# A graph-network layer with float32 products: raw weights landed in the low parts' memory, four places for the input rows, the first stage run over all tiles before the second

### What does this kernel compute?

```python
xn = _layernorm(x, axis=-1)
# in the graph layer, for each of 8 relations r:
mean = segment_sum(xn[src] * mask, dst) / max(cnt, 1)
out = out + mean @ weight[r]          # weight[r] is 1024x1024
...
x = x + gnn(xn) + mix(xn)             # mix: xn @ Wq, xn @ Wk, xn @ Wv, xn @ Wg, then @ Wo
x = x + ffn(_layernorm(x))            # W_i, W_c, W_o
```

### What was edited?

The raw weight granules, which had five places of their own in turn, are loaded into the memory of `Wlo`, where the subtraction then works in place. The input rows `xr` and `xnb` have four places, not two. The units of the first stage come first, units 0 to 9, one tile each, then those of the second, 10 to 19. So a new tile is normalised and transposed in each of the first units (`LN_AT`, `TURN_AT`). The loads of a stage's weights stand in units 0 to 3 of the stage ahead, after the last product that reads the memory, and the splits in its units 2, 4, 6 and 8. The low parts of granules 2 and 3 are made by GpSimd. The first loads stand in the order x0, four granules, x1 to x3, four granules, and the edges behind them.

```diff
+XS = 4
+POOL_LO = (2, 3)
-UNIT = [(s, t) for t in range(T) for s in range(2)]
+UNIT = [(s, t) for s in range(2) for t in range(T)]
+LN_AT = {t - 2: t for t in range(2, T)}
+TURN_AT = {t - 1: t for t in range(1, T)}
...
-        Wraw = put("Wraw", [128, 2, 2, H])
+        Wraw = at(top[0] - 8 * K * H, "Wraw", [128, 2, K, H])
-        xr = at(M, "xr", [128, 2, D])
-        xnb = at(M + 8192, "xnb", [128, 2, D])
-        wx_at = M + 16384
-        wx = at(wx_at, "wx", [128, 3, 2, H])
+        xr = at(M, "xr", [128, XS, D])
+        xnb = at(M + 16384, "xnb", [128, XS, D])
...
+        def load_beside(q):
+            s, i = UNIT[q]
+            n = GRAN * (s + 1) + i
+            return range(n, n + 1) if 0 < s and s + 1 < STAGES and i < GRAN else range(0)
         def split_beside(q):
-            if q == 19:
-                return range(2 * GRAN, 3 * GRAN)
-            if q < 20:
-                return range(0)
             s, i = UNIT[q]
-            if s + 1 < STAGES and i in (1, 3, 5, 7):
-                n = GRAN * (s + 1) + i // 2
-                return range(n, n + 1)
-            return range(0)
+            n = GRAN * (s + 1) + i // 2 - 1
+            return range(n, n + 1) if s + 1 < STAGES and i in (2, 4, 6, 8) else range(0)
...
             def load_w(n):
-                before_n = raw_before(n)
-                if before_n is not None:
-                    sp.wait_ge(w_lo, before_n + 1)
                 s, g = divmod(n, GRAN)
+                if s >= 2:
+                    sp.wait_ge(prod, LAST[s - 2] + 1)
...
             load_x(0)
-            load_w(0)
-            load_w(1)
-            load_x(1)
-            for n in range(2, 5):
+            for n in range(4):
+                load_w(n)
+            for t in range(1, 4):
+                load_x(t)
+            for n in range(4, 8):
                 load_w(n)
             (the edges)
-            for n in range(5, 8):
-                load_w(n)
...
             x_rows(0)
-            next_x(0)
-            load_w(8)
-            load_w(9)
             for q in range(UNITS + 1):
-                if q < 20 and q % 2 == 1 and (q + 1) // 2 < T:
-                    x_rows((q + 1) // 2)
-                if 2 <= q < 20 and q % 2 == 0:
-                    next_x(q // 2)
-                for n in split_beside(q - 1) if 20 < q < UNITS + 1 else ():
-                    if n + 2 < GRAN * STAGES:
-                        load_w(n + 2)
+                if q in TURN_AT:
+                    x_rows(TURN_AT[q])
+                if q in LN_AT and 2 <= LN_AT[q] < T - XS + 2:
+                    next_x(LN_AT[q] - 2)
+                if q < UNITS:
+                    for n in load_beside(q):
+                        load_w(n)
...
         TensorE
-                if q < 18 and q % 2 == 1 and k == 2:
-                    turn_x((q + 1) // 2)
+                if q in TURN_AT and k == 2:
+                    turn_x(TURN_AT[q])
...
         ScalarE
-            for n in range(0, 2):
+            for n in range(3):
                 hi_w(n)
             hi_turned(0, x_turned, 1, x_hi)
-            for n in range(2, 8):
+            for n in range(3, 4):
                 hi_w(n)
...
         VectorE
             ln_x(0)
             lo_w(0)
+            lo_w(1)
             lo_turned(0, x_hi, 1, x_lo)
-            for n in range(1, 4):
-                lo_w(n)
             ln_x(1)
-            for n in range(4, 8):
-                lo_w(n)
...
-                    if k == 4 and q < 18 and q % 2 == 1:
-                        lo_turned((q + 1) // 2, x_hi, (q + 1) // 2 + 1, x_lo)
-                    if k == 0 and q < 16 and q % 2 == 0:
-                        ln_x(q // 2 + 2)
+                    if k == 4 and q in TURN_AT:
+                        lo_turned(TURN_AT[q], x_hi, TURN_AT[q] + 1, x_lo)
+                    if k == 0 and q in LN_AT:
+                        ln_x(LN_AT[q])
...
         GpSimd
+            for n in POOL_LO:
+                pool.wait_ge(w_hi, n + 1)
+                nc.gpsimd.tensor_tensor(granule(Wlo, n), granule(Wraw, n), granule(Whi, n).bitcast(F32),
+                                        ALU.subtract).then_inc(w_lo_pool, 1)
             rows_sum(0)
...
             edge_codes()
-            pool.wait_ge(w_lo, 5)
             rows_sum(1)
```

More of the change, by code:

```diff
@@ L238, in build @@
         Wlo = put("Wlo", [128, 2, K, H], F32R)
-        Wraw = put("Wraw", [128, 2, 2, H])
+        Wraw = at(top[0] - 8 * K * H, "Wraw", [128, 2, K, H])
         M = top[0]
         end = nc.sbuf_usable_end
-        xr = at(M, "xr", [128, 2, D])
-        xnb = at(M + 8192, "xnb", [128, 2, D])
-        wx_at = M + 16384
-        wx = at(wx_at, "wx", [128, 3, 2, H])
-        e_at = wx_at + 12288
+        xr = at(M, "xr", [128, XS, D])
+        xnb = at(M + 16384, "xnb", [128, XS, D])
+        e_at = M + 32768
         raw_edges = at(e_at, "raw_edges", [128, 4, EC], I32)
@@ L254, in build @@
         samples = at(e_at + 8992, "samples", [128, EC // RUN])
-        assert e_at + 9024 <= end
-        odd_places = at(wx_at + 11264, "odd_places", [128, 2 * RUN])
-        next_places = at(wx_at + 11776, "next_places", [128, 2 * RUN])
+        odd_places = at(e_at + 9024, "odd_places", [128, 2 * RUN])
+        next_places = at(e_at + 9536, "next_places", [128, 2 * RUN])
+        assert e_at + 10048 <= M + 44512
         nodes = at(M + 44512, "nodes", [128, T], I32)
@@ L335, in turned_rows @@
             return tp[:, :, :].rearrange("p h (b n) -> p (h b) n", n=128)[:, :, 0:w]
-        w_raw = [sem(f"w_raw{i}") for i in range(5)]
-        w_hi, w_lo, prod = sem("w_hi"), sem("w_lo"), sem("prod")
+        w_raw = [sem(f"w_raw{i}") for i in range(2 * GRAN)]
+        w_hi, w_lo, w_lo_pool, prod = sem("w_hi"), sem("w_lo"), sem("w_lo_pool"), sem("prod")
         evac_a, evac_v = sem("evac_a"), sem("evac_v")
@@ L342, in build @@
         dve_step, pool_step = sem("dve_step"), sem("pool_step")
-        x_in = [sem(f"x_in{i}") for i in range(2)]
-        xn_st = [sem(f"xn_st{i}") for i in range(2)]
-        xs_st = [sem(f"xs_st{i}") for i in range(2)]
+        x_in = [sem(f"x_in{i}") for i in range(XS)]
+        xn_st = [sem(f"xn_st{i}") for i in range(XS)]
+        xs_st = [sem(f"xs_st{i}") for i in range(XS)]
         ln_done, xs_made, x_turned, x_hi, x_lo = (
@@ L393, in build @@
         bias_of = {R_: bias, X_: b_gate, I_: b_i, T_: b_c, F_: b_o}
[L396 to L411, removed]
         def granule(a, n):
@@ L416, in granule, with wait_w_lo, x_tiles @@
             return a[:, s % 2, 2 * g:2 * g + 2, :]
+        def wait_w_lo(engine, n):
+            if n in POOL_LO:
+                engine.wait_ge(w_lo_pool, POOL_LO.index(n) + 1)
+            else:
+                engine.wait_ge(w_lo, n + 1 - sum(m < n for m in POOL_LO))
+        def load_beside(q):
+            s, i = UNIT[q]
+            n = GRAN * (s + 1) + i
+            return range(n, n + 1) if 0 < s and s + 1 < STAGES and i < GRAN else range(0)
         def split_beside(q):
-            if q == 19:
-                return range(2 * GRAN, 3 * GRAN)
-            if q < 20:
-                return range(0)
             s, i = UNIT[q]
-            if s + 1 < STAGES and i in (1, 3, 5, 7):
-                n = GRAN * (s + 1) + i // 2
-                return range(n, n + 1)
-            return range(0)
+            n = GRAN * (s + 1) + i // 2 - 1
+            return range(n, n + 1) if s + 1 < STAGES and i in (2, 4, 6, 8) else range(0)
+        def x_tiles(i):
+            return len(range(i, T, XS))
         def wait_evicted(engine, q):
@@ L490, in load_w @@
             def load_w(n):
-                before_n = raw_before(n)
-                if before_n is not None:
-                    sp.wait_ge(w_lo, before_n + 1)
                 s, g = divmod(n, GRAN)
-                sp.dma_start(raw(n), source_of(s)[g * 256:(g + 1) * 256, :].rearrange("(b p) n -> p b n", p=128)
-                             ).then_inc(w_raw[raw_place(n)], 16)
+                if s >= 2:
+                    sp.wait_ge(prod, LAST[s - 2] + 1)
+                sp.dma_start(granule(Wraw, n), source_of(s)[g * 256:(g + 1) * 256, :].rearrange("(b p) n -> p b n", p=128)
+                             ).then_inc(w_raw[n % (2 * GRAN)], 16)
             def load_x(t):
-                sp.dma_start(xr[0:width(t), t % 2, :], x[rows(t), :]).then_inc(x_in[t % 2], 16)
+                sp.dma_start(xr[0:width(t), t % XS, :], x[rows(t), :]).then_inc(x_in[t % XS], 16)
             def load_bias(n):
@@ L556, in load_samples @@
                 sp.wait_ge(codes_st, 48)
-                for i in range(2):
-                    sp.wait_ge(xn_st[i], 16 * (T // 2))
-                    sp.wait_ge(xs_st[i], 16 * (T // 2))
+                for i in range(XS):
+                    sp.wait_ge(xn_st[i], 16 * x_tiles(i))
+                    sp.wait_ge(xs_st[i], 16 * x_tiles(i))
                 sp.dma_start(sample_row[:, :], sample_d.rearrange("(o n) -> o n", o=1).to_broadcast([128, SAMPLES])
```

(60 more changed lines are left out.)

### Where does the old version spend its time?

How to read it: one execution, slowest core, us unless ns; L and a number is a source line. 1 busy time by engine, 2 the same in 40 slices (tenths; PEclk the granted TensorE clock), 3 DMA queues, 4 the chain that set the end, 5 groups by cost and what they waited for, 6 DMA issues and landing times.

```text
span 2251.6 us, 25006 instructions
## 1 busy us (share of the span) xinstructions
PE 2200.0 (98%) x9810; PEld 1796.0 (80%) x9810; DVE 1250.4 (56%) x1647; ACT 439.0 (19%) x623; POOL 715.0 (32%) x589
## 2 busy tenths in 40 slices
PE   5999999999999999999999999999998999999999
PEld 4878888878888888888888888998886787888887
DVE  6423478736666666666665666748852358234233
ACT  2121111111111111100221200222321214221121
POOL 3203001045555555544544355611112253000000
PEclk9999999999999999999999999999999999999999
DMA  6433322347788889775878788961138765113112
GB/s 221 180 114 114 107 84 71 112 152 242 246 295 289 300 301 302 250 256 173 290 228 287 235 279 291 323 212 32 63 95 309 263 212 178 43 57 116 46 38 77
DMA packets 193601, 421.20 MB, mean 187 GB/s; under 512 B 34247, under 2 KB 51016, under 8 KB 193482
## 3 DMA queue, kind: packets, MB, share of 16 engines
q1 hardware_dynamic: 130282, 233.70, 30.8%
q0 software_dynamic: 63200, 185.89, 24.8%
HBM read 356.94 MB, written 103.66 MB: 205 GB/s over the span
## 4 chain that ended last, share of the span: by engine, by line
PE 68%; issue 5%; DMA 3%; POOL 1%; DVE 1%; SPq 1%; ACT 0%; POOLq 0%; DVEq 0%; ACTq 0%
PE acc L925 61%; PE acc L920 5%; DMA th_d<-tu 1%; POOL o L1745 1%; DMA uio<-u_d 1%; PE tp L795 1%; DMA tx<-xn_d 1%; PE tp L823 0%; PE misc L823 0%; POOL tu L1749 0%; DMA o<-g_d 0%; POOL slot_d L1626 0%; SPq L582 0%; DVE aTlo L1084 0%; DVE x_scale L1474 0%
## 5 line engine op out<-in xcount | busy, mean ns | idle before, releaser
L925 PE MATMUL acc<-Whi,aThi 128*128 128x512 f32 (+1 forms) x2720 | 1080.7, 397 | 15.9 <-DVE aTlo L1084 10.3
L925 PE MATMUL acc<-Whi,aTlo 128*128 128x512 f32 (+1 forms) x2720 | 1073.7, 395 | 0.0
L925 PE MATMUL acc<-Wlo,aThi 128*128 128x512 f32 (+1 forms) x2720 | 1070.9, 394 | 0.0
L1639 POOL DMA_INDIRECT ring<-y_d,edge x390 | 480.7, 1232 | 446.8 <-DVE U L1279 169.2
L925 PEld LDWEIGHTS acc<-Whi,aThi 128*128 128x128 f32 (+1 forms) x2720 | 505.9, 186 | 140.5 <-DVE aTlo L1084 11.2
L925 PEld LDWEIGHTS acc<-Whi,aTlo 128*128 128x128 f32 (+1 forms) x2720 | 505.6, 186 | 127.0
L925 PEld LDWEIGHTS acc<-Wlo,aThi 128*128 128x128 f32 (+1 forms) x2720 | 506.9, 186 | 124.4 <-issue 0.2
L1079 DVE TENSOR_TENSOR Wlo<-Wraw,Whi 128x1024 fp32r<-128x1024 f32 x149 | 187.0, 1256 | 289.0 <-ACT Whi L935 288.6
L960 ACT COPY res<-acc 128x512 f32<-128x512 f32 (+1 forms) x180 | 105.8, 588 | 846.0 <-PE acc L925 824.7
L1279 DVE SCALAR_TENSOR_TENSOR U<-ring,edge,U 128x1024 f32<-128x1024 f32 x180 | 230.4, 1280 | 29.8 <-DMA ring<-y_d,edge 29.3
L1279 DVE SCALAR_TENSOR_TENSOR odd<-ring,edge,odd 128x1024 f32<-128x1024 f32 x170 | 217.7, 1280 | 44.0 <-DMA ring<-y_d,edge 43.7
(11 more groups left out here) (170 smaller groups left out, 1121.8 us busy)
## 6 DMA issues: line engine op xcount, KB each, us to landing
y_d<-res SPq DMA_DIRECT2D x144, 256.0 KB
Wraw<-in_L_gnn_weight SPq DMA_DIRECT2D x61, 512.0 KB, 4.7
Wraw<-in_L_gnn_w_gate SPq DMA_DIRECT2D x16, 512.0 KB, 6.3
ring<-y_d,edge POOLq DMA_INDIRECT x390, 6.4
xr<-in_x SPq DMA_DIRECT2D x9, 512.0 KB, 3.7
xn_d<-xnb SPq DMA_DIRECT2D x9, 512.0 KB, 3.0
xs_d<-xr SPq DMA_DIRECT2D x9, 512.0 KB, 3.8
ur_d<-res SPq DMA_DIRECT2D x18, 256.0 KB
```

The costliest lines, as they stand in the source:

```text
L925: mm = nc.tensor.matmul(to, a[:, k, rows(i)], b[:, s % 2, k, :], start=start, stop=stop)
L1639: pool.indirect_dma_start(ring[:, j % RING, :], None, a, bass.IndirectOffsetOnAxis(ap=index, axis=0), bounds_check=top - 1, oob_is_err=Fal ...
```

### How fast was the old version?

| | |
|---|---|
| median of 3 runs | 2251.19 us (2249.06 to 2252.33) |
| profiled execution, its own time | 2253.43 us |
| its span in the profile | 2251.6 us |
| TensorE busy | 2200.0 us, 98% |
| VectorE, ScalarE, GpSimd busy | 1250.4, 439.0, 715.0 us |
| first transpose, first product of unit 0 | at 9.38 us, at 13.69 us |
| TensorE busy and granted clock, 0 to 28 us | 13.90 us, 0.95 |
| the same, 28 to 56 us | 18.51 us, 0.87 |
| the same, 140 to 168 us | 26.29 us, 1.00 |
| six other stretches of 0 to 400 us, from 56 us on | TensorE busy throughout |

### What happened to the run time?

The kernel needs nearly the same time, 0.42% less.

The changed kernel takes 2241.08 us (median of 5 runs, 2239.66 to 2242.35); the kernel before took 2251.11 us beside it (5 runs, 2248.67 to 2252.33). The ratio is 0.9958, with a 95% interval of 0.9944 to 0.9973: 10.0 us faster, between about 6 and 13. The profiled execution took 2242.35 us, its span is 2240.5 us (2251.6 before).

What follows compares the result with a forecast made beforehand. TensorE was taken to bound the kernel, with only its idle time near the start to be won. Unit 20 beginning near 145 us instead of near 153, 7.5 us earlier, gave 2243.7 us, range 2237 to 2252.

Steps and rivals of the forecast that it cites:

- all of it, 7.5 us, is won before unit 20: First two stages: unit 20 begins 7.5 us earlier, by winning TensorE's idle time near the start.
- Tile 2 waited for tile 1's row sum behind the edge codes: Old kernel's start: tile 2's load, issued at 32.56 us, waited for GpSimd's sum behind edge codes begun at 20.04.
- The load of tile 4 would stand behind the edge codes: New kernel's start: codes near 22 us, load near 33.5, rows near 37, VectorE frees tile 3 near 43.
- Unit 0 would idle about 3 us for tile 1: New kernel, unit 0's third step: about 3 us idle behind tile 1's 4.8 us normalisation, some at lower clock.
- Unit 20 near 153 before and near 145 after: Start of the third stage: unit 20 begins near 153 us before and near 145 after, 7.5 us earlier.
- The first sum: Old kernel: unit 2 at 42.0 us, then 18 units, 8 transposes, 1 us lower clock and a Wlo wait give near 153.
- 1.7 us of waiting for Wlo: Old kernel: the last Wlo wait, about 1.7 us, counted before unit 20 begins.
- The second: New kernel: from tile 3 free near 43 us, 6.6 us of TensorE a unit plus small waits, unit 20 near 145.
- small waits: New kernel, from tile 3 to unit 20: about 1.5 us of small waits.
- Later stages would be untouched: Third stage on: weights loaded at least two units (11 us) ahead of the split, which should hold; no gain counted there.

### Why the time was forecast nearly right, and its sum was not

**The outcome.** 2243.7 us with 2237 to 2252 was forecast, 2241.08 us was measured. The direction and the size held, but largely by luck, for the gain is not where the forecast put it. It said that all of it, 7.5 us, is won before unit 20, the first of the third stage, mostly by a new tile being ready sooner. The traces show nothing won there: unit 20 begins at 149.9 to 151.7 us in four traces with the old beginning and at 150.2 to 151.8 us in four with the new one. The 10.0 us may themselves be on the high side: in three later sets the kernel before had medians of 2249.63, 2248.55 and 2248.34 us, which lie 7.3 to 8.6 us above the changed kernel's.

**The main cause.** The kernel is faster behind the first two stages, and what makes it so is the new way in which the weights come in. They no longer pass through two raw places that are refilled one by one (three more serve only at the start), but land together, early, in memory that is free. From unit 21 to unit 328 (the end of the stages that make x1) four traces with the old weight schedule took 1745.9 to 1751.5 us and seven with the new one 1740.1 to 1746.3 us (means 1747.6 and 1742.5, so about 5 us). The slowest trace of either kind has one long wait for u that seems to be chance; without these two the means are 4.4 us apart. All of it lies in the stages where u and x1 are transposed beside the products; the 280 units ahead of them take 1564.5 to 1565.0 us in every trace, and the units behind them 335.6 us. With the raw weights in the low parts' memory and their new schedule kept, but the old order of the stages and two places for the rows, the kernel took 2237.79 us, ratio 0.9952 (0.9934 to 0.9970). So the whole gain is there without the new order and without the four places. That kernel keeps also the new order of the first loads and GpSimd's two low parts, but these concern the first eight granules alone.

A smaller part, 2.0 to 2.3 us, is won in unit 20 itself: from its start to that of unit 21 pass 5.5 us in the five traces with the new order, and 7.5 to 7.8 in the four of the old weight schedule. In the old kernel TensorE waited there twice for a low part made only then, 0.78 and 0.92 us:

```profile
154.46 0.50 PE L925 MATMUL acc<-Whi,aThi 128*128 128x512 f32 x1 [0.78 <-DVE Wlo L1079]
157.05 0.50 PE L925 MATMUL acc<-Whi,aThi 128*128 128x512 f32 x1 [0.92 <-DVE Wlo L1079]
```

This part needs the new order too, in which the third stage's weights can be loaded beside the whole second stage: with the new weight schedule and the old order TensorE still waited there for low parts, 1.6 us with four places for the rows and 1.8 with two. Together about 2 and 5 us make some 7 us, within the interval of the measured 10.0 (6 to 13).

The beginning is a balance of its own, which single traces put as follows. At unit 21 the kernel before stands at 158.5 us. With the new weight schedule and the new first loads it stands at 153.5, with four places for the rows as well at 148.1, and with the new order on top, which is the changed kernel, at 155.7.

**Shown and not shown.** That the late gain goes with the new weight schedule is shown by the traces above; which part of the schedule does it is not. For the x1 stage (units 306 to 328) the mechanism is seen and partly tested. In the old kernel SyncE waited, ahead of each weight load, until a low part was made; the rows that this stage adds, issued behind it, came late and in pairs, GpSimd's sums fell on VectorE's short steps, and the transposes waited 2.9 us for aTlo. These waits come to 1.6 to 2.9 us in the four traces with the old schedule and to 0 to 0.7 in six with the new. With only SyncE's wait put back into the changed kernel they were 1.7 us, and the stage gave back 1.9 of its 3.2 us (133.9 against 132.0 and 135.2). But a second trace of the old kernel had 133.9 as well, so the amount is rough, and the whole time, 2243.05 us, is not clear of the changed kernel's (ratios to the kernel before 0.9975 and 0.9958, with intervals that overlap). With the splits alone moved, in the old kernel or in the new, this stage did not change (135.2 and 131.8), nor with the weight loads put behind the others in each unit (135.2). For the stage of u, the old schedule took 46.4 to 51.7 us from unit 301 to 306 and the new one 43.8 to 49.1. Without the two traces with the long wait it is 46.4 to 47.5 against 43.8 to 46.5, which almost touch. The wait of SyncE put back did not move it (44.5), and what the new schedule changes there stays open.

**Step by step.**

- *Tile 2 waited for tile 1's row sum behind the edge codes, in the old kernel.* Wrong reading. With two places tile 2 takes the place of tile 0, whose sum was done by 12.6 us. Its store was issued only near 27, since SyncE stood at three weight loads whose places were in use:

```profile
11.90 14.24 SPq L495 DMA_DIRECT2D Wraw<-in_L_gnn_weight  x3
...
27.17 0.43 SPq L699 DMA_DIRECT2D xs_d<-xr  x1
```

  With the raw weights in the low parts' memory and two places kept, in the old order, the load of tile 2 went out at 25.1 us and not 32.6. That TensorE's 8.0 us hung on this late load was right, what held the load was not.
- *The load of tile 4 would stand behind the edge codes in the new kernel.* Right, and its times were early by 1.6 to 3.5 us: codes at 25.5 (22 was said), load at 35.1 (33.5), rows at 39.9 (37), tile 3 ready at 45.8 (43). The load stands in SyncE's order behind the store of tile 1's sum, and that sum stood behind the codes. With this sum alone put ahead of them the kernel took 2236.1 us and unit 20 began 5.1 us sooner.
- *Unit 0 would idle about 3 us for tile 1, which takes 4.8 us to normalise.* The term was too small: the normalisation ran from 13.54 to 20.47 us, 6.9 us, since one step of it lasted 2.08 us under GpSimd's work, as told below, and the idle time was 3.92 us. The products also stayed slow for longer, at 0.63 us each up to 26.1 us (0.40 later), where in the kernel before they were faster from 18.1 us on. Unit 1 began at 28.3. None of this reached unit 20, since unit 3 waited for tile 3 in any case.
- *Unit 20 near 153 before and near 145 after.* Measured 150.7 and 150.2. The first sum comes to 152.3 by its own terms, and its 1.7 us of waiting for Wlo fell into unit 20 and not ahead of it. The second was too early by 5 us: 3 us since unit 3 began at 46.0 and not 43, some 2 us (an estimate) for 4.3 us of half clock behind that wait, which was put at nothing there, and 2.1 us of small waits where 1.5 were said.
- *Later stages would be untouched.* This term was put at nothing, and that failed: 8.3 us were won between units 21 and 328 in the pair of traces, about 5 in the means. It made up for the gain that was missing at the start, and so the forecast time came near by luck. That the weights would be there in time held: TensorE no longer waits for Wlo anywhere.
- *The new order.* It had no price of its own in the forecast. It costs: with the old order and all else of the change, adjusted to it, unit 20 began at 141.6 us (8.6 sooner) and the kernel took 2235.15 us, since a new tile is then wanted only every second unit. The four places earn 6.2 us in that order (147.8 with two), and running the first stage over all tiles spends it again.

### What carries over to other kernels?

Before crediting a change with the stage it was made for, set the start of the same unit side by side in both traces, all the way to the end; here the changed kernel was 0.5 us ahead where the stages end that it was made for, and 11.1 at the end. An engine that issues transfers in order passes each wait on to all that stands behind it: look for a long time at one issue, and give what it loads a place that is free early. And take a second trace of the old kernel before explaining a few us, for here two traces of the same kernel differed by 5.6 us, mostly through one wait and the slower clock behind it.

### What did the runs show of the hardware?

Short steps of VectorE stretch under GpSimd when they read two operands. In the changed kernel a product of two 128x1 columns, 0.16 us otherwise, lasted until GpSimd's sum was over (18.36 and 18.34 us):

```profile
15.99 2.35 POOL L1591 TENSOR_TENSOR xr<-xr,xnb 128x1024 f32<-128x1024 f32 x1
...
16.09 0.15 DVE L1087 TENSOR_SCALAR stats<-stats 128x1 f32<-128x1 f32 x1
16.28 2.08 DVE L1088 TENSOR_TENSOR stats<-stats 128x1 f32<-128x1 f32 x1
```

The one-operand step ahead of it kept its 0.15 us beside the same sum, and `aTlo`, which reads one operand from PSUM, kept 1.21 to 1.23 us everywhere, while `Wlo`, with both in SBUF, took up to 2.5 us when it began under a sum of GpSimd (1.22 alone). The Trainium skill's page "SBUF — State Buffer", section "SBUF: two separate sides", says that a VectorE instruction with two SBUF inputs and a GpSimd instruction that reads SBUF share one pair of ports, that whichever starts first holds it for its whole length, and that the other is blocked. The trace agrees, with the 2.08 us above. It agrees the other way round too: in the kernel before, a `Wlo` that began first kept its 1.22 us, and the sum beside it took 3.26 us, where later ones take 2.4.

```profile
9.15 1.22 DVE L1079 TENSOR_TENSOR Wlo<-Wraw,Whi 128x1024 fp32r<-128x1024 f32 x1
...
9.32 3.26 POOL L1602 TENSOR_TENSOR xr<-xr,xnb 128x1024 f32<-128x1024 f32 x1 [7.83 <-DVE xnb L1110]
```

TensorE's clock fell to half (1.2 of 2.4 GHz) beside short waits: in the changed kernel it was at 0.5 for 6.8 us from 43.4 us on, and the wait of 4.6 us had begun at 41.4. Where that wait was gone, with tile 1's sum moved, the granted clock from 28 to 56 us was 1.00 and not 0.88. A wait near the start thus costs more than its length.
